# A message-passing layer with layer norm: the node stage unrolled with x loaded 18 tiles ahead, its Newton steps on GpSimd, and repeated rows searched one tile earlier

### Which function is being tuned?

```python
xj = x[dst]                                        # gathered for each edge
m  = tensor_product(xj, edge_attr) + linear(xj)    # message
agg = segment_sum(m, src, N)                       # summed into the rows of src
u  = tensor_product(x, agg) + linear(x)            # linear in agg: done edge by edge, then scatter-added
y  = x + (x + u)                                   # so y = u_edges + (2 I + L) x
out = (y - mean(y)) / sqrt(var(y) + 1e-5)          # over the 160 features
```

### What does the change do?

It does three things. (1) The loops of the node stage are unrolled in the program, and x has 18 buffers in place of 4: seven in memory that the last edge tile no longer needs, loaded during that tile, eleven loaded once its products are contracted; tile 18 on is loaded when a buffer comes free. (2) After mean and variance, VectorE does the reciprocal alone, for the tile before, between its two passes of statistics; the addition of epsilon goes to GpSimd and into the bias of ScalarE's root, and the five Newton steps go to GpSimd. (3) The search of repeats of tile t runs in tile t (its `same` in step 5, its count of earlier ones in step 7) and not in tile t + 1; `mark_prior` moves on GpSimd to the place behind the scatters, ahead of the tile's last pair of additions. Only the last part, `first_of` and `sidx`, stays in tile t + 1.

```diff
+        early = [front[:, n * XW:(n + 1) * XW] for n in range(5)]
+        early += [spare_rx[1][:, n * XW:(n + 1) * XW] for n in range(2)]
+        late = [flat_arena[:, free + n * XW:free + (n + 1) * XW] for n in range((36 * T - free) // XW)]
+        late += [spare_rx[0][:, n * XW:(n + 1) * XW] for n in range(2)]
+        late += [weights[:, n * XW:(n + 1) * XW] for n in range(3)]
+        xslots = early + late
+        NXS = len(xslots)
...
+            sp.wait_ge(aux_evac, body_pos(TILES - 1, True, False).before)
+            sp.wait_ge(made, op_after(TILES - 2, S - 1, OPS - 1))
+            for n in range(len(early)):
+                x_loads(n)
             sp.wait_ge(a_used, TILES * 2 * S)
             sp.wait_ge(z_used, TILES * S)
             sp.wait_ge(q_used, TILES * S)
-            for n in range(NB):
-                x_loads(n, n)
+            for n in range(len(early), NXS):
+                x_loads(n)
             sp.wait_ge(scattered, 16 * J * TILES)
-            for n in range(NB):
-                acc_load(n, n)
...
-            with sp.Fori(1, NT // NB) as i:
-                for b in range(NB):
-                    next_loads(NB * i + b, b)
+            for n in range(NT):
+                if n >= NB:
+                    sp.wait_ge(n_norm, n - NB + 1)
+                acc_load(n, n % NB)
+                if n >= NB and NXS + n - NB < NT:
+                    sp.wait_ge(n_lin, n - NB + 1)
+                    x_loads(NXS + n - NB)
...
@@ gpsimd
-                if back:
-                    mark_prior(b)
                 add_components(t, 0, fresh)
...
                     scatter(b, 3, pos)
+                mark_prior(t)
                 add_components(t, 3, fresh)
...
+            def node_scale(n):
+                b = n % NB
+                pool.wait_ge(n_aggr, n + 1)
+                pool.tensor_scalar(ve[:, b, :], mv[:, b, :, 1], 1.0, EPS, ALU.mult, ALU.add).then_inc(n_mv, 1)
+                pool.wait_ge(n_inv, n + 1)
+                pool.tensor_tensor(hv[:, b, :], r0[:, b, :], r0[:, b, :], ALU.mult).then_inc(n_step, 1)
...
+                pool.tensor_tensor(nb[:, b, :], mv[:, b, :, 0], h2[:, b, :], ALU.mult)
+                pool.tensor_scalar(rs[:, b, :], h2[:, b, :], -1.0, 0.0, ALU.mult, ALU.add).then_inc(n_rs, 1)
...
@@ scalar
                     if back and s == 0:
                         acc_out(t - 1)
-                        repeats(t - 1, 0)
-                        repeats(t - 1, 1)
-                    if back and s in (2, 3):
-                        repeats(t - 1, s, first)
+                    if back and s == 2:
+                        repeats(t - 1, 3, first)
+                    if s == 5:
+                        repeats(t, 0)
+                        repeats(t, 1)
+                    if s == 7:
+                        repeats(t, 2)
...
             acc_out(TILES - 1)
-            for step in range(4):
-                repeats(TILES - 1, step)
+            repeats(TILES - 1, 3)
...
@@ vector
                 last.then_inc(n_stats, 1)
+                if n:
+                    node_inv(n - 1)
                 dve.wait_ge(n_stats, n + 1)
...
-                dve.tensor_scalar(ve[:, b, :], mv[:, b, :, 1], EPS, None, ALU.add).then_inc(n_mv, 1)
-
-            def node_scale(n, b):
+
+            def node_inv(n):
+                b = n % NB
                 dve.wait_ge(n_sd, n + 1)
-                dve.reciprocal(r0[:, b, :], sd[:, b, :]).then_inc(n_step, 1)
-                dve.wait_ge(n_step, n * 4 + 1)
-                dve.tensor_tensor(hv[:, b, :], r0[:, b, :], r0[:, b, :], ALU.mult).then_inc(n_step, 1)
...
-                dve.scalar_tensor_tensor(nb[:, b, :], mv[:, b, :, 0], -1.0, rs[:, b, :], ALU.mult, ALU.mult
-                                         ).then_inc(n_rs, 1)
+                dve.reciprocal(r0[:, b, :], sd[:, b, :]).then_inc(n_inv, 1)
```

More of the change, by code:

```diff
@@ L132, in build @@
         zeros = sb("zeros", [P, 1, 2 * C])
[L134 to L137, removed]
+        weights = sb("weights", [128, NC * F0 + S * F0 + S * 128 + 5 * 128])
+        W000 = weights[:, 0:2048].rearrange("p (c w) -> p c w", w=F0)
+        W110 = weights[:, 2048:2560].rearrange("p (c w) -> p c w", w=F0)
+        WT = weights[:, 2560:3584].rearrange("p (c w) -> p c w", w=128)
+        WM = weights[:, 3584:4224].rearrange("p (c w) -> p c w", w=128)
         WL = sb("WL", [128, 2, 128])
@@ L143, in build @@
         acur = sb("acur", [P, J, 4])
[L144 to L147, removed]
+        front = sb("front", [P, J * (C + FRONT_PAD + C + C + KF) + 5 * T])
+        G = front[:, 0:640].rearrange("p (j c) -> p j c", j=J)
+        XI = front[:, 640:1536].rearrange("p (j c) -> p j c", j=J)
+        R = front[:, 1536:2176].rearrange("p (j c) -> p j c", j=J)
+        F = front[:, 2176:4608].rearrange("p (j c) -> p j c", j=J)
+        FT = front[:, 4608:7168].rearrange("p (n e) -> p n e", n=5)
         SX = sb("SX", [P, J, NG, 32], b16)
-        FT = sb("FT", [128, 5, T])
         ST = sb("ST", [128, 2, 5, T], b16)
@@ L171, in build @@
         one = sb("one", [P, 1])
+        eps = sb("eps", [P, 1])
         sidx = sb("sidx", [P, J], i32)
[L174 to L182, removed]
+        ya, yo = (flat_arena[:, o * NB * JN * C:(o + 1) * NB * JN * C].rearrange("p (b f) -> p b f", b=NB) for o in (0, 1))
+        XW = TN + TN // JQ
+        free = 2 * NB * JN * C
+        small = flat_arena[:, free:free + 15 * NB * JN]
+        free += 15 * NB * JN
+        stats, mv, ve, sd, r0, hv, rs, nb, h2 = (
+            small[:, o * NB * JN:(o + w) * NB * JN].rearrange("p (b j w) -> p b j w", b=NB, w=w)
+            for o, w in ((0, 6), (6, 2), (8, 1), (9, 1), (10, 1), (11, 1), (12, 1), (13, 1), (14, 1)))
+        ve, sd, r0, hv, rs, nb, h2 = (a[:, :, :, 0] for a in (ve, sd, r0, hv, rs, nb, h2))
+        spare_rx = [RX[:, par, :, :].rearrange("p n e -> p (n e)") for par in range(2)]
+        early = [front[:, n * XW:(n + 1) * XW] for n in range(5)]
[5 more added lines that the diff above has]
+        NXS = len(xslots)
         psum = ctx.enter_context(nc.psum_tensor("banks", [128, 8, 512], f32))
@@ L210, in build @@
         scattered = sem("scattered")
-        nx_in = [sem(f"nx_in{b}") for b in range(NB)]
+        nx_in = [sem(f"nx_in{b}") for b in range(NXS)]
         na_in = [sem(f"na_in{b}") for b in range(NB)]
@@ L215, in build @@
         n_stats, n_aggr, n_mv, n_sd = sem("n_stats"), sem("n_aggr"), sem("n_mv"), sem("n_sd")
-        n_step, n_rs0, n_rs = sem("n_step"), sem("n_rs0"), sem("n_rs")
+        n_inv, n_step, n_rs = sem("n_inv"), sem("n_step"), sem("n_rs")
         n_norm = sem("n_norm")
@@ L258, in _, with x_loads @@
                 load_rows(t)
-            def x_loads(n, b):
-                sp.dma_start(xa[:, b, :], xT[0:128, bass.ds(n * TN, TN)]).then_inc(nx_in[b], 16)
-                sp.dma_start(xb[:, b, :], xQ[:, bass.ds(n * (TN // JQ), TN // JQ)]).then_inc(nx_in[b], 16)
+            def x_loads(n):
+                slot = xslots[n % NXS]
+                sp.dma_start(slot[:, 0:TN], xT[0:128, n * TN:(n + 1) * TN]).then_inc(nx_in[n % NXS], 16)
+                sp.dma_start(slot[:, TN:XW], xQ[:, n * (TN // JQ):(n + 1) * (TN // JQ)]).then_inc(nx_in[n % NXS], 16)
             def first_row(n):
-                return N - TN if isinstance(n, int) and n == NT - 1 else n * TN
+                return N - TN if n == NT - 1 else n * TN
             def acc_load(n, b):
-                sp.dma_start(ya[:, b, :], acc[bass.ds(first_row(n), TN), :].rearrange("(p j) c -> p (j c)", p=P)
+                sp.dma_start(ya[:, b, :], acc[first_row(n):first_row(n) + TN, :].rearrange("(p j) c -> p (j c)", p=P)
                              ).then_inc(na_in[b], 16)
+            sp.wait_ge(aux_evac, body_pos(TILES - 1, True, False).before)
+            sp.wait_ge(made, op_after(TILES - 2, S - 1, OPS - 1))
+            for n in range(len(early)):
+                x_loads(n)
             sp.wait_ge(a_used, TILES * 2 * S)
@@ L273, in _ @@
             sp.wait_ge(q_used, TILES * S)
-            for n in range(NB):
-                x_loads(n, n)
+            for n in range(len(early), NXS):
+                x_loads(n)
             sp.wait_ge(scattered, 16 * J * TILES)
-            for n in range(NB):
-                acc_load(n, n)
[L280 to L284, removed]
-            with sp.Fori(1, NT // NB) as i:
-                for b in range(NB):
-                    next_loads(NB * i + b, b)
-            for n in range(NT // NB * NB, NT):
-                next_loads(n, n % NB)
+            for n in range(NT):
[5 more added lines that the diff above has]
+                    x_loads(NXS + n - NB)
             for b in range(NB):
@@ L379, in mark_prior @@
                 if not (isinstance(b, int) and b == 0):
-                    pool.wait_ge(sidx_made, b)
+                    pool.wait_ge(dup_made, b)
                 pool.tensor_tensor(prior[:, :, :], same[:, :, :],
@@ L432, in _ @@
             body(TILES - 1, True, False)
```

(83 more changed lines are left out.)

### What did one profiled run look like?

The page is one execution under the profiler, slowest core; times in us unless marked ns, Lnnn a source line. Parts: engine busy times, 40 slices in busy tenths (PEclk is TensorE's granted clock), DMA queues, the critical chain, the costliest instruction groups (busy, mean ns, idle before and its releaser), DMA issues.

```text
span 3531.0 us, 55227 instructions
## 1 busy us (share of the span) xinstructions
PE 3275.6 (93%) x18424; PEld 1162.4 (33%) x18473; DVE 3135.8 (89%) x2797; ACT 1190.3 (34%) x2855; POOL 1999.0 (57%) x1329
## 2 busy tenths in 40 slices
PE   5999999999999999999999999999999999995664
PEld 1333333333333332333333333323333333233564
DVE  3999899999998999999989999999899999995998
ACT  2233233333332333333323333333233233322666
POOL 4666666656666666565666665656666656642000
PEclk9999999999999999999999999999999999997777
DMA  4810101101101011011010110110101101103998
GB/s 147 295 20 16 23 17 20 20 17 23 18 17 23 17 20 20 17 22 17 18 24 17 20 20 17 22 18 17 24 18 19 21 17 21 19 11 115 342 346 297
DMA packets 110381, 193.38 MB, mean 55 GB/s; under 512 B 14865, under 2 KB 78225, under 8 KB 110225
## 3 DMA queue, kind: packets, MB, share of 16 engines
q1 hardware_dynamic: 56256, 112.70, 9.3%
q0 software_dynamic: 47040, 48.21, 8.1%
q10 hardware_dynamic: 7056, 32.12, 2.2%
HBM read 112.68 MB, written 80.28 MB: 55 GB/s over the span
## 4 chain that ended last, share of the span: by engine, by line
PE 82%; DVE 12%; issue 4%; DMA 1%; ACT 1%; POOL 0%; DVEq 0%; SPq 0%; POOLq 0%; ACTq 0%
PE banks L776 20%; PE banks L796 20%; PE banks L768 12%; PE banks L754 7%; PE banks L843 4%; PE banks L836 4%; DVE arena L654 4%; DVE arena L699 3%; PE banks L763 3%; PE banks L848 2%; PE banks L851 2%; PE banks L831 2%; PE banks L840 1%; PE banks L841 1%; PE banks L784 1%
## 5 line engine op out<-in xcount | busy, mean ns | idle before, releaser
L667 DVE TENSOR_TENSOR arena<-banks,RX 128x3072 f32<-128x3072 f32 x392 | 1313.5, 3351 | 23.9 <-PE banks L769 21.9
L776 PE MATMUL banks<-arena,W 128*64 128x512 f32 x3136 | 846.8, 618 | 0.0
L796 PE MATMUL banks<-arena,sum 128*32 128x512 f32 x4704 | 752.1, 599 | 0.1
L372 POOL TENSOR_TENSOR arena<-arena 128x1024 f32<-128x1024 f32 x196 | 465.5, 2375 | 484.7 <-DVE arena L659 484.7
L659 DVE TENSOR_TENSOR arena<-banks,RX 128x1536 f32<-128x1536 f32 x392 | 687.7, 1754 | 26.7
L654 DVE TENSOR_TENSOR arena<-banks,RX 128x1024 f32<-128x1024 f32 x392 | 479.2, 1222 | 216.1 <-PE banks L754 209.5
L802 PE MATMUL banks<-arena,W 128*32 128x512 f32 x1176 | 559.8, 598 | 0.0
L649 DVE TENSOR_TENSOR arena<-banks,RX 128x1024 f32<-128x1024 f32 x392 | 476.4, 1215 | 56.9 <-ACT RX L484 55.3
L768 PE MATMUL banks<-RX,WT 64*128 64x512 f32 x784 | 442.0, 644 | 70.3 <-DVE arena L654 70.3
L484 ACT ACTIVATE RX<-banks 128x512 f32<-128x512 f32 x343 | 204.9, 597 | 878.6 <-PE banks L843 502.1
L374 POOL TENSOR_TENSOR arena<-arena 128x1024 f32<-128x1024 f32 x196 | 463.5, 2365 | 15.4
(11 more groups left out here) (82 smaller groups left out, 3554.2 us busy)
## 6 DMA issues: line engine op xcount, KB each, us to landing
acc<-zeros SPq DMA_DIRECT2D x49, 640.0 KB, 9.2
arena<-acc SPq DMA_DIRECT2D x49, 640.0 KB, 5.4
out_dram<-arena ACTq DMA_DIRECT2D x49, 640.0 KB, 5.7
arena<-xT_dram SPq DMA_DIRECT2D x49, 512.0 KB, 6.0
rows<-srcT_dram SPq DMA_DIRECT2D x49, 256.0 KB, 3.2
arena<-xQ_dram SPq DMA_DIRECT2D x49, 128.0 KB, 6.0
G<-x_dram,icur POOLq DMA_INDIRECT x196, 2.6
XI<-x_dram,icur POOLq DMA_INDIRECT x196
```

The source lines that it names most:

```text
L372: pool.tensor_tensor(q, PB[:, g:g + 2, 0, :], PB[:, g:g + 2, 1, :], ALU.add).then_inc(q_half, 1)
L667: dve.tensor_tensor(ZZ[:, h, :, :].rearrange("p (n k) e -> p n k e", n=2), high[:, 0:2, 0:T].rearrange("p n (k e) -> p n k e", k=1) .to_br ...
L776: last = pe.matmul(acc0[64 * q:64 * q + 64, 0:T], W000[:, 4 * s + i, :], PA[:, s % 2, i, :], start=(s == 0 and half == 0), stop=False)
L796: last = pe.matmul(acc1[32 * k:32 * k + 32, 0:T], sum4[:, 28 - 4 * s:60 - 4 * s], ZZ[:, s % 2, 3 * n + k, :], start=(s == 0 and n == 0), s ...
```

### How fast was the old version?

| | |
|---|---|
| median of 3 runs | 3530.5 us (3530.14 to 3533.65) |
| the profiled execution: own time, span | 3532.82 us, 3531.0 us |
| busy PE, DVE, ACT, POOL | 93%, 89%, 34%, 57% |
| mean granted clock of TensorE | 0.975 |
| first and last add of a node tile (DVE L693) | 3241.81 us, 3514.12 us |
| one scatter (POOL L362), one product `same` x `earlier` (POOL L381) | 1609 ns, 1283 ns |

### What was expected?

The node stage decides: DMA transfers bound its first 31 tiles, VectorE's pace or the acc buffers' round the last 18. Savings of 8 + 18 us there and 3 us behind the last edge tile sum to 29: 3502 us, between 3491 and 3514.

### What happened to the run time?

Change in run time: -0.77%.

The changed kernel takes 3505.1 us (median of 4, 3501.3 to 3507.5) against 3532.1 us before in the same series: ratio 0.9923, 95% interval 0.9906 to 0.9940.

| stretch, from the two timelines | before, us | after, us | less |
|---|---|---|---|
| up to the last product of the last edge tile (starts at) | 3199.31 | 3197.61 | 1.7 |
| from there to the first add of the node stage | 42.50 | 41.78 | 0.7 |
| the 48 steps from the first add to the last | 272.31 | 247.15 | 25.2 |
| from the last add to the end of the span | 16.88 | 15.96 | 0.9 |

What follows compares the result with a forecast made beforehand.

Steps and rivals of the forecast that it cites:

- The sum: Whole kernel: 8 + 18 + 3 = 29 us saved, so 3502 us; faster by over 0.2% was given 0.93.
- 26 us from the node stage: Node stage: 8 us saved over the first 31 tiles and 18 us over the last 18.
- the DMA engines allow no less than 5.4 us a tile while x is loaded: Node stage, first 31 tiles: 1.97 MB a tile at 366 GB/s take 5.4 us, so 0.25 us saved each.
- this round: Node stage, last 18 tiles: an acc buffer is added, normalized and reloaded within four tiles; 4.65 us a tile taken.
- VectorE's own need: Node stage: with only the reciprocal left of 1.29 us of small steps, VectorE needs about 4.5 us a tile.
- about 8 and 18 us forecast: Node stage: 31 x 0.25 = 8 us saved while x loads, then 18 x 1.0 = 18 us in the last tiles.
- the earlier start of the scatters: Behind the last edge tile: most of TensorE's 5.69 us wait moves into the tile; first scatter some 4 us earlier.
- x loads beside them: Behind the last edge tile: eleven x tiles may slow the four scatters by one or two us, leaving 3 us gained.
- The edge loop is unchanged: Edge loop: the split of x comes about 1.3 us later, but TensorE reads it 3.4 us after it is made; no change.
- the moved count of repeats: Edge loop, end of step 7: delays the split of x by about 1.3 us, without effect on the time.
- the strongest way to a slower kernel: Edge loop: the moved search makes TensorE wait 1 us in each of 48 tiles, 3550 us; slower at all: 0.03.

### Why was the prediction right in its sum and wrong in what holds the node stage?

The main cause of the 27 us is the node stage: its 48 steps from add to add fell from 272.3 to 247.2 us, because VectorE no longer does the Newton steps (its own work a tile fell from about 5.6 to 4.20 us) and because x is loaded early enough that TensorE does not hold VectorE up for it. Neither alone is enough: with the Newton steps back on VectorE the kernel took 3522.5 us, with x in four slots as before 3520.4 us (VectorE then waited 43.1 us for TensorE, and TensorE for x), with both parts of the change 3505.1, before it 3532.1. The costs of undoing, 17, 15 and (for the search of repeats) 7 us, add up to 39 and not to 27, since the first two need each other: with only one of them the 48 steps took 265.6 or 269.0 us.

- **The sum.** Forecast were 3502 us and 26 us from the node stage; measured 3505.1 and 25.2. The sign, the place and the size of this term hold; the size came out by luck, as the two next points show.
- **That the DMA engines allow no less than 5.4 us a tile while x is loaded was wrong.** The step divided 344 GB/s by the busy share of 0.94 and took the quotient, 366 GB/s, for what the engines can move. In the changed kernel they already moved 382 GB/s from 3300 to 3350 us. With a fifth acc buffer, and the same bytes to load and store, they moved 411 GB/s from 3350 to 3400 us, where the changed kernel moved 366, and the tiles beside x loads went from 5.30 to 4.82 us. The busy share was 0.99 at 366 GB/s and 1.03 at 411: near 1, it did not say that no more would fit. The Trainium skill, in "Perfetto Trace Analysis", section Roofline, puts the ceiling of one core's 16 DMA engines at about 435 GB/s; the 411 GB/s here come near it and do not pass it. By that figure of the page, 1.97 MB would be an estimated 4.5 us a tile.
- **What held the stage instead is the round of four acc buffers.** A buffer is loaded again only after the add, the reciprocal (behind the next tile's statistics), the Newton steps and the normalization: 21.5 us for one buffer in the trace, so 5.38 us a tile; 39 of the 49 adds, the first among them, waited for acc, 40 us in all without the first. With a fifth buffer, taken from the output's, the last 13 tiles ran at 4.21 us and the kernel at 3478.8 us. The prediction named this round, but only for the tiles without x loads, and put them at 4.65 us without adding the round up: measured 4.95. Acc's load, a part of it, went from 5.4 us (median from issue to landing) to 6.9. VectorE's own need was forecast a little too high, 4.5 us for 4.20, which did not matter under this round. So the split was off, about 8 and 18 us forecast, 14 and 11 measured (31 steps at 5.22 us, 17 at 5.02, against 5.67 before): two errors that nearly cancelled, and that is luck.
- **The end of the edge stage: gain and cost were both too small.** Behind the last edge tile, 4 us were forecast from the earlier start of the scatters and 1 us lost to x loads beside them. The start is 8.4 us earlier, 6.7 without what had been gained before; the third and fourth scatter start 6 us later relative to the first than before. Net 0.7 us and not 3. With eight x slots in place of 18 the three gaps were 4.8, 4.3 and 4.3 us in place of 8.45, 7.45 and 4.34, so it is the late x loads that slow them. The search itself is worth more than the net shows: put back, it cost 4.7 us up to the first add.
- **The edge loop is unchanged, as forecast.** It took 3074.0 us after and 3074.2 before; in one edge tile timed, the moved count of repeats takes 1.1 of the 3.4 us that lay between the split of x and its first reader (1.3 were forecast), and 2.3 are left. That a wait of 1 us a tile might arise there, the strongest way to a slower kernel, did not come about.
- **Moving small steps to GpSimd did not slow VectorE.** GpSimd's seven small operations a tile (0.20 us each) run beside VectorE's variance step and its next add. The variance step takes 0.64 us as it did before, and the add 1.19 us where VectorE waits for nothing, against 1.23. The Trainium skill warns, in "Perfetto Trace Analysis", section Optimizing Scalar/DVE Operations, that the two engines share a read port of SBUF and that moving work between them might not help. The trace shows no sign of that for these operations.

With five buffers the DMA engines moved 410 GB/s on average from 3260 to 3400 us, and at that rate 1.97 MB take an estimated 4.8 us, about the 4.82 measured. So in these tiles the transfers may now be the limit, at a higher rate than was forecast. No run separates them there from what is left of the round: VectorE still waited 16.3 us for acc behind the first tile.

### What carries over to other kernels?

Taking work off the engine that sets the pace is worth only what the next limit leaves. Before such a change, add up one round of each buffer (from load issue to load issue) and divide by the number of buffers: here about 20 to 21.5 us over four, 5.0 to 5.4 us a tile, were above the new 4.2 us, and a fifth buffer was worth nearly as much as the whole change (26 and 27 us). A DMA share of 0.94 to 0.99 does not by itself show a limit by transfers: here 366 GB/s at 0.99 became 411 at 1.03. Loads brought forward into an idle stretch are not free if a chain of small transfers runs there: one step of it went from 4.3 to 7.5 us.

### What did the runs show of the hardware that was not expected?

Indirect scatters of 128 rows, one after the other, started 4.3 us apart on quiet DMA engines, and 7.5 to 8.5 us apart while x tiles were loading, although GpSimd issues the scatters and SyncE the loads, and the program makes neither wait for the other there. The same product on GpSimd, 128 x 512 `same` x `earlier`, took 1.86 us at its new place in the edge tile and 1.28 us at the old (1.29 with the search put back). At the new place its record starts 0.55 us before that of the scatter ahead of it on the same engine ends (2107.71 against 2106.67 + 1.59), so it is likely that the records overlap and the work is no slower; that was not tried.
